# Rotating the first stage's queries and keys on VectorE, and planning with newly read durations

## The chip, the cores and the metric

The kernel runs on one core of one Trainium2 chip. The metric is the device time of one execution in microseconds (us). A core has five engines that run side by side and meet only at semaphores: TensorE (PE in the profile; PEld is its weight load), VectorE (DVE), ScalarE (ACT), GpSimd (POOL) and SyncE (SP), which here issues every DMA.

## What is computed

Two layers over four sequences of 1024 tokens with 256 features each. Every layer normalises its input and adds an attention (16 heads of 16 features) and a feed-forward part to it. Only the first layer's attention rotates its queries and keys, and only that rotation is moved by the change.

```python
x = L0_attn_x                                   # (4, 1024, 256) float32
xn = layernorm(x)
x = x + L0_attn(xn) + L0_ffn(xn)
xn = layernorm(x)
x = x + L1_attn(xn) + L1_ffn(xn)

# L0_attn: causal, softmax(Q K^T / 4) V, heads of 16
Q, K, V = (proj(W, b) for W, b in ((Wq, bq), (Wk, bk), (Wv, bv)))
Q = Q * cos + rotate_half(Q) * sin              # the rotation
K = K * cos + rotate_half(K) * sin
# L0_ffn: router over 32 slots, top 2, softmax gates, rank-16 expert matrices
# L1_attn: no rotation, masked scores are zeros that stay in the softmax
# L1_ffn: layernorm, sign of the weight, scale, gamma, beta
```

## The kernel before, in words

**Stages.** The kernel works through eight stages `(sequence, layer)`, in the order (0,0) (1,0) (0,1) (1,1) (2,0) (3,0) (2,1) (3,1). While the attention of stage k runs, the preparation of stage k+1 (normalisation, transposes, projections, gating, feed-forward) is threaded into it. Before stage 0 there is nothing to thread into, so the first 107 us are a lead-in.

**Attention.** A stage has four groups of four heads. For a group, TensorE first makes all score blocks once for their row maxima: 38 units, each into one of four PSUM banks `WB`, and VectorE reduces each unit (`row_maxima`, line 1049). `split_maxima` turns the maxima into bf16 parts, a transpose and a DMA send them into the query stack `QS`. Then TensorE makes the scores again, with the maxima subtracted by extra rows (`scores`, lines 1236 and 1239), into three banks `ST`; ScalarE takes the exponential (line 816); TensorE multiplies by the values (line 1258). The scores use bf16 stacks `QS` and `KS`: each projected value is split into three bf16 parts, and twelve DMAs for each half of the heads put them in place (line 570).

**Projection and rotation.** Queries and keys of a stage come in eight chunks of 128 features by 512 tokens (`chunk`: kind, half of the heads, half of the tokens); chunks 0 to 3 are the first eight heads, 4 to 7 the others. In a first-layer stage a chunk is rotated in one of two ways:

- on VectorE (`projected` of `dve`, lines 950 to 954): two instructions write bank times sin with halves exchanged into `rope_b`, one multiplies the bank by cos, one adds. Before, this is so for chunks 0 to 3 of stage 0.
- on ScalarE and GpSimd (the list `ROTATED`): ScalarE copies the bank with its halves exchanged (`halves_exchanged`, two instructions, line 748) and straight (`projected` of `act`, line 732); GpSimd multiplies by sin, multiplies by cos and subtracts (`rotate`, lines 656, 657, 660). Before, this is so for chunks 4 to 7 of stage 0 and all chunks of the other first-layer stages.

After it, ScalarE and GpSimd split the chunk into parts in turns (`first`, `rest`, `second`, `third`: lines 782, 665, 787, 672). For chunk 4 the first of these waits until the first half's stacks have landed.

**Other steps of a first-layer stage.** Router, gating (`gating`, lines 971 to 1006: a chain of small VectorE instructions, each waiting for the one before; `moe` 1 is the prefix sum of line 983, five adds; one exponential on ScalarE before the last part), hidden units (`hU`, line 1015, eight a stage, each followed by a transpose `gT` and a product `ffn`), values (`v`, line 1041), biases on GpSimd (line 647).

**Order.** No engine chooses at run time: each runs a list that a planner (`plan`, `run_plan`) wrote out. A step has an engine, a planned cost in ns, a due time, the steps it waits for, and a lag until its readers see it. `run_plan` places again and again the step with the earliest possible start over all engines; on one engine, steps of equal start go by due time. Two rules tie the engines together: TensorE fills the four `WB` banks in a ring, so a fill waits until the bank four fills back is empty; and VectorE and ScalarE each empty their banks in the order in which TensorE filled them. A step that TensorE fills inherits the waits of the step that empties it, except those on a swap or a split. Due times come from `lead` = 95 us and phases of 215 and 175 us; the maxima of the first head group have 20 us, the hidden units of stage 0 from 34 us on, the chunks 4 to 7 of stage 0 from 47.5 us on, its values 90.7 us.

Of the kernel before, what the change touches and what calls it, by code (L numbers as in the profile page):

```python
# [84 lines left out]

ROTATED = [(k, c) for k, (_, l) in enumerate(STAGES) if l == 0 for c in range(NW) if k or c >= NW // 2]

# [9 lines left out]
def plan():  # L97
# [4 lines left out]
    def job(eng, step, cost, due, after, lag=60.0):  # L102
        jobs[eng, step] = (cost, due, after, lag)
# [21 lines left out]
    for k, (b, l) in enumerate(STAGES):  # L125
# [11 lines left out]
        for i in range(4):  # L137
            src = [("sp", ("load", k))] if l == 0 else [("dve", ("wo", old, i))]
            job("dve", ("stats", k, i), 850, at(0.01 * i), src)
        job("dve", ("aggr", k), 1500 + 600 * l, at(0.04), [("dve", ("stats", k, i)) for i in range(4)]  # L140
# [4 lines left out]
        for i in range(4):  # L145
            prev = [("pe", ("xT", k, i - 2))] if i >= 2 else []

            gone = []
            if k:
                gone = [("pe", ("v", k - 1, 3)), ("pe", ("qk", k - 1, NW - 1)), ("pe", ("ffn", k - 1, 3))]  # L150
                gone += [("pe", ("hU", k - 1, NT - 1)), ("pe", ("router", k - 1))] if STAGES[k - 1][1] == 0 else []
            if old >= 0:
                prev = prev + [("dve", ("wo", old, 3))]
            job("dve", ("norm", k, i), 820, at(0.05 + 0.01 * i), [("dve", ("root", k))] + prev)
            job("pe", ("xT", k, i), 460, at(0.05 + 0.01 * i), [("dve", ("norm", k, i))] + gone, PE_LAG)
            job("act", ("xT", k, i), ac(512), at(0.05 + 0.01 * i), [("pe", ("xT", k, i))])
# [3 lines left out]
        for c in range(NW):  # L160
# [6 lines left out]
            if (k, c) in ROTATED:  # L167
                i = ROTATED.index((k, c))
                used = [("pool", ("rope",) + ROTATED[i - 1])] if i else [("dve", ("qk", 0, NW // 2 - 1))]
                job("act", ("swap", k, c, 0), 690, due, [("pe", ("qk", k, c))] + used)  # L170
                job("act", ("swap", k, c, 1), 690, due, [("pe", ("qk", k, c))] + used)
                job("act", ("qk", k, c), 690, due, [("act", ("swap", k, c, i)) for i in range(2)] + slot)
                job("pool", ("rope", k, c), 3850, due, [done])
                done = ("pool", ("rope", k, c))
            else:
                job(done[0], done[1], 3100 if l == 0 else ac(512), due, [("pe", ("qk", k, c))] + slot)
            job("act", ("first", k, c), 640, due, [done] + land)
# [13 lines left out]
        if l == 0:  # L191
# [4 lines left out]
            held = [("dve", ("hU", j, NT - 1)) for j in range(k) if STAGES[j][1] == 0][-1:]  # L196
            for j, cost in enumerate((3400, 2400, 3150)):
                job("dve", ("moe", k, j), cost, at(0.24 + 0.03 * j), [done] + held)
                done = ("dve", ("moe", k, j))
            job("act", ("moe", k), 500, at(0.3), [done])  # L200
            job("dve", ("moe", k, 3), 4500, at(0.33), [("act", ("moe", k)), ("dve", ("gate",))])
            for n in range(NT):
# [28 lines left out]
        for g in range(NG):  # L231
            gs = t0 + g * tg
            turn = (k, g - 1) if g else ((k - 1, NG - 1) if k else None)
            for i, (seg, qb, j, n, wd, diag) in enumerate(MAXU):
                due = gs - 1.4 * tg + 0.8 * tg * i / NMX if k or g else 20e3 + i
                job("pe", ("max", k, g, i), mm(n * wd, 1) + 60 * n * diag, due, [("sp", ("stack", k, g // 2, NSTACK - 1))]
                    + ([("pe", ("max",) + turn + (NMX - 1,))] if turn else []), PE_LAG)
                before = ("rows", k, g - 1) if g else (("rows", k - 1, NG - 1) if k else None)
                job("dve", ("max", k, g, i), n * wd / 0.96 + 125, due, [("pe", ("max", k, g, i))]
                    + ([("dve", ("split",) + before[1:])] if before else []))  # L240
            last = [("dve", ("max", k, g, i)) for i in range(NMX)]
            job("dve", ("split", k, g), 1400 + 750 * l, gs - 0.2 * tg, last + ([("act", before)] if before else [])
                + ([("pool", ("ev", past[-1], g))] if l and past else []))
# [12 lines left out]
            for u, (half, kb, j, n, w) in enumerate(EXPU):  # L256
# [15 lines left out]
                free += [("act", ("exp", o // NEX // NG, o // NEX % NG, o % NEX)) for o in last_u]  # L272
                job("act", ("exp", k, g, u), ac(n * w), due, [("pe", ("st", k, g, u))] + free)

# [13 lines left out]
            for t in range(2):  # L288
# [5 lines left out]
                gone = [("pe", ("aT", k - 1, 2 * t + i)) for i in range(2)] if k and g == 0 else []  # L294
                job("dve", ("out", k, g, t), 1250 + 1000 * l, due, [("pe", ("out", k, g, t))] + gone
                    + ([("pool", ("ev", k, g))] if l else []))
# [102 lines left out]
def build(nc, a, out):  # L399
    ctx = ExitStack()  # L400
    with ctx:
# [302 lines left out]
        def _(act):  # L704
# [32 lines left out]
            def halves_exchanged(k, c, part):  # L737
# [3 lines left out]
                if i:  # L741
                    act.wait_ge(rotated, i)
                else:
                    act.wait_ge(*empty(("qk", 0, NW // 2 - 1)))
                    act.wait_ge(w_in["first"], W_IN["first"])
# [592 lines left out]
```

## Time and profile before

| what | us |
|---|---|
| median of three runs | 1519.29 |
| lowest and highest run | 1517.33, 1524.02 |
| the profiled execution, whole | 1520.53 |
| its span, first to last instruction | 1518.4 |
| TensorE busy in the span | 1450.5 |
| VectorE busy | 1066.4 |
| ScalarE busy | 916.9 |
| GpSimd busy | 336.6 |

The profile is of one execution. A busy TensorE is not one at its peak: its matmuls are pipelined and their ends are modelled, and its clock is granted at one of two levels, 1.2 or 2.4 GHz (0.50 or 1.00 in the profile's rows). Idle time of an engine that nothing waits for costs nothing.

### The profile page before, as it was taken

To read this page: it belongs to the slowest core of one execution; us is meant where nothing else is said; L and a number is where in the kernel's file an instruction comes from. 1 tells how busy PE (TensorE), PEld (TensorE's weight loads), DVE (VectorE), ACT (ScalarE), POOL (GpSimd) and SP (SyncE) were. 2 spreads that over 40 slices of the span, in tenths; PEclk is the share of its full clock that TensorE was granted. 3 is DMA by queue.
4 is the path that set the end of the run, shared out by engine and by line. 5 is a ranking of instruction groups with operands and counts; after the bars stand their busy time and mean duration, and the time that the engine had idled before them with its cause. 6 is when DMAs were issued, how large, how long until landed. Compare 5 with 4: busy or idle time off the path is not lost.

```text
span 1518.4 us, 27171 instructions
## 1 busy us (share of the span) xinstructions
PE 1450.5 (96%) x10398; PEld 814.2 (54%) x10398; DVE 1066.4 (70%) x2434; ACT 916.9 (60%) x1761; POOL 336.6 (22%) x303
## 2 busy tenths in 40 slices
PE   6799999999999999998999989999999999999997
PEld 4365455655457554654555645556554655457444
DVE  6957865778686778578667687477777678785851
ACT  3546656466665756566565565754757576664674
POOL 5333333030202202125140053500302130201000
PEclk9699999999999999999999999999999999999999
DMA  7221030300303030410300502103030300303000
GB/s 216 56 53 33 2 84 2 73 14 2 85 4 82 2 85 2 99 43 1 85 2 5 137 1 53 33 2 84 2 85 2 84 2 2 85 14 100 2 2 28
DMA packets 44096, 66.29 MB, mean 44 GB/s; under 512 B 7328, under 2 KB 18880, under 8 KB 43968
## 3 DMA queue, kind: packets, MB, share of 16 engines
q1 hardware_dynamic: 43968, 64.56, 17.8%
q8 instruction: 83, 1.36, 0.4%
q14 instruction: 45, 0.37, 0.1%
HBM read 9.23 MB, written 4.19 MB: 9 GB/s over the span
## 4 chain that ended last, share of the span: by engine, by line
PE 83%; DVE 9%; ACT 5%; issue 2%; POOL 1%; DMA 0%; ACTq 0%; DVEq 0%
PE WB L1111 25%; PE O L1258 16%; PE WB L1211 16%; PE ST L1236 14%; PE ST L1239 4%; PE WB L1214 3%; ACT PT L816 3%; DVE mxa L1049 2%; PE WB L1266 2%; DVE suffix L983 1%; PE WB L1136 1%; PE WB L1177 1%; DVE mxb L1049 1%; PE WB L1274 1%; DVE attn L1083 1%
## 5 line engine op out<-in xcount | busy, mean ns | idle before, releaser
L816 ACT ACTIVATE PT<-ST 128x512 f32<-128x512 f32 (+1 forms) x1216 | 625.0, 581 | 269.1 <-PE ST L1239 218.7
L1049 DVE TENSOR_REDUCE mxa<-WB 128x1 f32<-128x512 f32 (+3 forms) x864 | 528.4, 663 | 155.3 <-PE WB L1214 99.8
L1236 PE MATMUL ST<-QS,KS 99*128 99x512 bf16 (+3 forms) x1536 | 432.8, 329 | 18.8 <-ACT PT L816 14.2
L1211 PE MATMUL WB<-KS,QS 96*128 96x512 bf16 (+3 forms) x1536 | 432.1, 332 | 8.7 <-ACT proj L732 3.7
L1258 PE MATMUL O<-PT,Vaug 128*17 128x512 f32 (+3 forms) x3072 | 285.0, 489 | 4.7 <-ACT PT L816 4.0
L1049 DVE TENSOR_REDUCE mxb<-WB 128x1 f32<-128x384 f32 (+3 forms) x352 | 212.9, 635 | 48.1 <-PE WB L1214 47.6
L1236 PEld LDWEIGHTS ST<-QS,KS 99*128 99x128 bf16 x1536 | 146.7, 98 | 171.8 <-ACT PT L816 65.5
L1211 PEld LDWEIGHTS WB<-KS,QS 96*128 96x128 bf16 x1536 | 146.8, 98 | 145.7 <-DVE mxa L1049 31.5
L1214 PE MATMUL WB<-negmask,identb 128*128 128x128 bf16 x1024 | 198.9, 221 | 0.0
L1239 PE MATMUL ST<-negmaskT,identb 128*128 128x128 bf16 x1024 | 198.0, 220 | 0.0
L1258 PEld LDWEIGHTS O<-PT,Vaug 128*17 128x17 f32 x3072 | 70.4, 96 | 155.7 <-issue 102.4
L1214 PEld LDWEIGHTS WB<-negmask,identb 128*128 128x128 bf16 x1024 | 101.1, 99 | 32.3 <-issue 7.3
L665 POOL TENSOR_TENSOR proj<-proj,parts 128x512 f32<-128x512 f32 x60 | 69.2, 1157 | 216.8 <-ACT parts L782 216.8
L1239 PEld LDWEIGHTS ST<-negmaskT,identb 128*128 128x128 bf16 x1024 | 100.6, 98 | 28.3 <-issue 1.5
L647 POOL TENSOR_TENSOR x<-x,brow 128x512 f32<-128x512 f32 x32 | 42.1, 1314 | 311.5 <-DVE xn L932 311.5
L672 POOL TENSOR_TENSOR parts<-proj,parts 128x512 bf16<-128x512 f32 x60 | 69.5, 1162 | 49.3 <-ACT parts L787 49.3
L694 POOL TENSOR_TENSOR ev<-later_v,e_all 128x544 f32<-128x544 f32 x16 | 17.8, 1111 | 267.5 <-DVE attn L1083 219.8
L1111 PE MATMUL WB<-xT,w_k 128*128 128x512 f32 x128 | 65.5, 636 | 9.3 <-DVE Vaug L1041 8.8
L1111 PE MATMUL WB<-xT,w_q 128*128 128x512 f32 x128 | 62.1, 608 | 2.3 <-DVE mxa L1049 1.2
L1111 PE MATMUL WB<-w_u,xT 128*128 128x512 f32 x128 | 61.7, 607 | 0.0
L1111 PE MATMUL WB<-w_v,ghT 128*128 128x256 f32 x256 | 61.7, 384 | 0.0
L1111 PE MATMUL WB<-w_o,xn 128*128 128x256 f32 x256 | 60.6, 385 | 0.1
(148 smaller groups left out, 1440.0 us busy)
## 6 DMA issues: line engine op xcount, KB each, us to landing
QS<-parts SPq DMA_DIRECT2D x96, 256.0 KB, 4.5
KS<-parts SPq DMA_DIRECT2D x96, 256.0 KB, 4.6
x<-in_x SPq DMA_DIRECT2D x4, 1024.0 KB, 5.6
out<-x SPq DMA_DIRECT2D x8, 512.0 KB, 3.0
QS<-nmT SPq DMA_DIRECT2D x32, 24.0 KB
w_q<-in_w_q SPq DMA_DIRECT2D x2, 256.0 KB, 6.0
w_k<-in_w_k SPq DMA_DIRECT2D x2, 256.0 KB, 6.0
cos<-in_cos SPq DMA_DIRECT2D x1, 512.0 KB, 5.4
```

What stands on the lines that cost most here:

```text
L647: pool.tensor_tensor(xs, xs, row, ALU.add).then_inc(biased.sem, 1)
L665: pool.tensor_tensor(unit_slot(k, c), unit_slot(k, c), parts[:, 0, kind, hf * BANK:(hf + 1) * BANK], ALU.subtract).then_inc(rest1.sem, 1)
L672: pool.tensor_tensor(parts[:, 2, kind, tok], unit_slot(k, c), parts[:, 1, kind, tok], ALU.subtract).then_inc(part3.sem, 1)
L816: act.activation(PT[:, q % PT_SLOTS, j:j + n, 0:wd], src, ACT.Exp, scale=float(SCALE[STAGES[k][1]])).then_inc(exp_done.sem, 1)
L1049: dve.tensor_reduce(dst, bank, AX.X, ALU.max).then_inc(emptied, 1)
L1111: mm = pe.matmul(dst, lhsT, rhs, start=(i == 0), stop=(i == len(pairs) - 1))
L1211: mm = pe.matmul(bank[:, q * wd:(q + 1) * wd], QS[0:KR, h + qb * P:h + (qb + 1) * P], KS[0:KR, h + seg * BANK:h + seg * BANK + wd], start= ...
L1214: mm = pe.matmul(bank[:, (q + 1) * wd - P:(q + 1) * wd], identb[:, :], negmask[:, :], start=False, stop=True)
L1236: mm = pe.matmul(ST[:, o + i * wd:o + (i + 1) * wd], KS[0:KM, h + kb * P:h + (kb + 1) * P], QS[0:KM, h + q0:h + q0 + wd], start=True, stop ...
L1239: mm = pe.matmul(ST[:, o + i * wd:o + i * wd + P], identb[:, :], negmaskT[:, :], start=False, stop=True)
L1258: mm = pe.matmul(O[32 * j:32 * j + VA, BANK - cols:BANK], Vaug[:, kb, h * VA:(h + 1) * VA], PT[:, slot, j, 0:cols], start=(kb == 0), stop= ...
L1266: mm = pe.transpose(bank[:, n * P:(n + 1) * P], OT[:, t, n * P:(n + 1) * P], ident[:, :])
```

## The change

`ROTATED` loses chunks 4 to 7 of stage 0: VectorE rotates them, straight from the bank, as it does chunks 0 to 3. With that ScalarE's three and GpSimd's three instructions for each of the four go away; the other first-layer stages keep theirs. The first rotation on GpSimd is now chunk 0 of stage 1, so the wait that keeps it off `rope_b` until VectorE is done names the last chunk of stage 0. Besides, eleven planned durations and two lags are replaced; this changes no instruction, only the order that the planner writes out.

```diff
-ROTATED = [(k, c) for k, (_, l) in enumerate(STAGES) if l == 0 for c in range(NW) if k or c >= NW // 2]
+ROTATED = [(k, c) for k, (_, l) in enumerate(STAGES) if l == 0 and k for c in range(NW)]
...
-            job("dve", ("stats", k, i), 850, at(0.01 * i), src)
+            job("dve", ("stats", k, i), 740, at(0.01 * i), src)
...
-            job("dve", ("norm", k, i), 820, at(0.05 + 0.01 * i), [("dve", ("root", k))] + prev)
+            job("dve", ("norm", k, i), 1080, at(0.05 + 0.01 * i), [("dve", ("root", k))] + prev)
...
-                used = [("pool", ("rope",) + ROTATED[i - 1])] if i else [("dve", ("qk", 0, NW // 2 - 1))]
+                used = [("pool", ("rope",) + ROTATED[i - 1])] if i else [("dve", ("qk", 0, NW - 1))]
...
-                job(done[0], done[1], 3100 if l == 0 else ac(512), due, [("pe", ("qk", k, c))] + slot)
+                job(done[0], done[1], 3020 if l == 0 else ac(512), due, [("pe", ("qk", k, c))] + slot)
...
-            for j, cost in enumerate((3400, 2400, 3150)):
+            for j, cost in enumerate((3000, 2400, 2600)):
...
-            job("dve", ("moe", k, 3), 4500, at(0.33), [("act", ("moe", k)), ("dve", ("gate",))])
+            job("dve", ("moe", k, 3), 3500, at(0.33), [("act", ("moe", k)), ("dve", ("gate",))])
...
-                job("dve", ("max", k, g, i), n * wd / 0.96 + 125, due, [("pe", ("max", k, g, i))]
-                    + ([("dve", ("split",) + before[1:])] if before else []))
+                job("dve", ("max", k, g, i), n * wd / 0.96 + 100, due, [("pe", ("max", k, g, i))]
+                    + ([("dve", ("split",) + before[1:])] if before else []), 90.0)
...
-            job("dve", ("split", k, g), 1400 + 750 * l, gs - 0.2 * tg, last + ([("act", before)] if before else [])
+            job("dve", ("split", k, g), 1200 + 250 * l, gs - 0.2 * tg, last + ([("act", before)] if before else [])
...
-                job("act", ("exp", k, g, u), ac(n * w), due, [("pe", ("st", k, g, u))] + free)
+                job("act", ("exp", k, g, u), ac(n * w) - 55, due, [("pe", ("st", k, g, u))] + free, 115.0)
...
-                job("dve", ("out", k, g, t), 1250 + 1000 * l, due, [("pe", ("out", k, g, t))] + gone
+                job("dve", ("out", k, g, t), 950 + 1050 * l, due, [("pe", ("out", k, g, t))] + gone
...
-                    act.wait_ge(*empty(("qk", 0, NW // 2 - 1)))
+                    act.wait_ge(*empty(("qk", 0, NW - 1)))
```

The lag of a step is 60 ns unless it is given; where 90.0 and 115.0 stand now, 60 stood.

## Rows read from the trace of the kernel before

**Rows 1.** The page's busy time of each engine, share of the span, instructions.

```profile
PE 1450.5 (96%) x10398; PEld 814.2 (54%) x10398; DVE 1066.4 (70%) x2434; ACT 916.9 (60%) x1761; POOL 336.6 (22%) x303
```

**Rows 2.** Windows: stretch, length, busy PE, PEld, DVE, ACT, POOL, granted clock, DMA.

```profile
0.00:80.00 80.00, 56.49 (x216) 30.28 (x216) 65.89 (x145) 34.50 (x45) 31.43 (x40) 0.83 0.46 129
80.00:107.00 27.00, 27.00 (x123) 18.14 (x122) 13.33 (x37) 12.16 (x19) 14.46 (x12) 1.00 0.07 18
...
140.00:215.00 75.00, 71.47 (x509) 39.36 (x508) 55.34 (x121) 43.25 (x83) 23.82 (x20) 0.98 0.20 43
...
640.00:720.00 80.00, 73.44 (x500) 40.01 (x497) 59.98 (x146) 51.71 (x100) 32.10 (x27) 0.96 0.08 28
...
885.00:925.00 40.00, 34.97 (x230) 17.58 (x229) 34.10 (x76) 26.23 (x50) 23.59 (x20) 0.96 0.00 1
```

**Rows 3.** Timeline of VectorE in the lead-in: start, duration, instructions merged.

```profile
18.89 1.51 DVE L950 SCALAR_TENSOR_TENSOR rope_b<-WB,bcol,sin 64x512 f32<-64x512 f32 x2
...
31.26 0.41 DVE L961 COPY suffix<-WB 128x256 f32<-128x256 f32 x1
...
34.09 1.24 DVE L977 TENSOR_TENSOR rc<-top 128x8 f32<-128x8 f32 x1
...
35.70 1.13 DVE L979 COPY suffix<-suffix 128x256 f32<-128x256 f32 x1
36.87 6.05 DVE L983 TENSOR_TENSOR suffix<-suffix 128x256 f32<-128x256 f32 x5
...
53.86 8.52 DVE L1049 TENSOR_REDUCE mxa<-WB 128x4 f32<-128x512 f32 x15
...
73.12 2.47 DVE L1049 TENSOR_REDUCE mxb<-WB 128x1 f32<-128x512 f32 x4
```

**Rows 4.** Timeline of TensorE: start, duration; in brackets idle before, releaser.

```profile
45.68 3.78 PE L1111 MATMUL WB<-xT,w_k 128*128 128x512 f32 x4 [8.84 <-DVE Vaug L1041]
49.25 3.96 PE L1111 MATMUL WB<-w_u,xT 128*128 128x512 f32 x8
...
73.86 1.97 PE L1177 MATMUL WB<-ident,gh 128*128 128x128 f32 x8
...
89.50 3.60 PE L1111 MATMUL WB<-w_u,xT 128*128 128x512 f32 x8
...
107.62 0.38 PE L1236 MATMUL ST<-QS,KS 99*128 99x512 bf16 x1
```

**Rows 5.** Windows of TensorE alone: stretch, length, busy, granted clock, DMA.

```profile
51.00:52.00 1.00, 1.00 (x4) 1.00 0.00 0
62.00:64.00 2.00, 2.00 (x7) 0.50 0.00 0
78.00:79.00 1.00, 1.00 (x5) 1.00 0.06 16
```

**Rows 6.** Single gating lines over the whole span: shortest, median, longest in ns.

```profile
L983 DVE TENSOR_TENSOR suffix<-suffix x20: 417/536/1407, 36.9 to 903.0; 128x256 f32<-128x256 f32 x20
...
L977 DVE TENSOR_TENSOR rc<-top x4: 158/165/1243, 34.1 to 892.4; 128x8 f32<-128x8 f32 x4
...
L979 DVE COPY suffix<-suffix x4: 294/713/1174, 35.7 to 893.0; 128x256 f32<-128x256 f32 x4
...
L1003 DVE TENSOR_TENSOR suffix<-r,awb x4: 424/425/1423, 47.8 to 915.3; 128x256 f32<-128x256 f32 x4
```

**Rows 7.** Timeline of GpSimd beside the gating.

```profile
37.91 1.45 POOL L656 TENSOR_TENSOR rope_b<-rope_b,sin 128x512 f32<-128x512 f32 x1
```

**Rows 8.** Groups by line, VectorE, 75.5 to 107 us: count, busy us, mean ns.

```profile
L1015 DVE TENSOR_TENSOR gh<-WB,r 128x512 f32<-128x512 f32 x6 | 4.1, 691 | 7.1 <-PE WB L1111 7.1
...
L892 DVE BATCH_NORM_STATS2 stats<-x 128x6 f32<-128x256 f32 x4 | 1.5, 412 | 0.0
```

**Rows 9.** Groups by line over the span: count, busy us, mean ns, idle before.

```profile
L748 ACT ACTIVATE rope_b<-WB,bcol 64x512 f32<-64x512 f32 x56 | 38.2, 682 | 30.8 <-PE WB L1111 30.2
...
L656 POOL TENSOR_TENSOR rope_b<-rope_b,sin 128x512 f32<-128x512 f32 x28 | 35.7, 1276 | 109.7 <-ACT proj L732 109.7
```

## The prediction

> **What bounds the kernel now.** I read the busy shares first, then the stages in windows, then the first 110 us engine by engine, because the diff's only change of work lies there. TensorE is busy for 1450.5 of 1518.4 us [rows 1]; so the time is TensorE's work, plus what it waits, plus what it loses at a low clock. The windows tell where that is [rows 2]: in the first 80 us TensorE is busy for 56.5 (23.5 idle), from 80 to 107 it never rests (27.00 of 27), and of the 44 us that are idle later (1438.4 less 1450.5 - 56.5) three stretches, 140 to 215, 640 to 720 and 885 to 925 us, hold 3.5 + 6.6 + 5.0 = 15.1. These three are where the first-layer steps (rotation on GpSimd, gating) run beside the attention of another stage. Their granted clock is 0.98, 0.96 and 0.96, which loses another 75 x 0.02 + 80 x 0.04 + 40 x 0.04 = 6.3 us. So 21.4 us there is all that better ordering could win in them.
>
> In the first 80 us VectorE is the busier engine: 65.9 against 56.5 [rows 2]. Its queue reads as follows [rows 3]: four rotations from 18.89 to 31.26 (3.09 us each), then the router copy and the gating, then from 53.86 the 38 row maxima of the first head group, back to back until 73.12 + 2.47 = 75.6. TensorE waits for it twice. It stands still for 8.84 us until 45.68, because the next bank is the second value projection's and VectorE empties that one only in the middle of the gating; and from 53 to 73.86 it is paced by the maxima, 21.7 us for what needs less [rows 4]. That the rows show it as busy there says little: at 62 to 64 us it is granted 0.50 (1.2 GHz) and still keeps up with VectorE; it was at 1.00 (2.4 GHz) at 51 and is again at 78 us, behind the dense work that sets in at 73.86 [rows 5]. From 73.86 on everything that is not yet done is paid by TensorE. That point, and what is done by then, is what the lead-in part of the change must be judged by.
>
> **The change part by part.** *The order of the lead-in.* The planner takes, for each engine, the step that can start first, then the one that is due first. Projection 4 now depends only on xT and a free bank, so by the planner's costs it can start behind projection 3 (at 26.4 us of the plan, added up), ahead of the router, which waits for the second wave of weights (0.6 + 6.5 + 4.5 + 8.0 + 9.0 = 28.6); projection 5 follows at 28.2, still ahead. VectorE empties banks in the order in which they are filled, so it rotates chunks 4 and 5 at once behind chunk 3 and the router copy comes behind both. Added ahead of the gating: 2 x 3.09 = 6.2 us [rows 3]. Queued behind that on VectorE are the router copy, the values' banks, the gating and the maxima, and TensorE waits for all of these.
>
> *What comes back.* In before, the gating runs beside the GpSimd rotation of chunk 4. The five prefix-sum adds take 6.05 us [rows 3]; the shortest of this line takes 0.42 us, the longest 1.41 [rows 6], and GpSimd's multiply beside them takes 1.45 [rows 7]. With GpSimd idle they need 5 x 0.42 plus the small gaps of the chain, some 2.25: 3.8 us back. The comparison at 34.09 takes 1.24 instead of 0.16, the copy at 35.70 takes 1.13 instead of 0.29 [rows 3, 6], beside other GpSimd work that is over before the gating's new place: 1.9 more. Together 5.7. Against it, the split of chunks 4 and 5 into bf16 parts will start on GpSimd at about 48 us, beside the last part of the gating; one collision there costs what it cost another add, 1.42 instead of 0.42 [rows 6], so 1.0. I take one; between none and three.
>
> *The maxima.* The first two hidden-layer units (hU) run ahead of the maxima in before. Now the gating ends after the stacks have landed, and the maxima, due at 20 us in the plan against 34 for hU, go first. So two evacuations of 0.69 and two pairs of statistics of 2 x 0.41 leave VectorE's queue ahead of the maxima: 1.38 + 1.64 = 3.0 [rows 8]. The first maximum moves by 6.2 - 5.7 + 1.0 - 3.0 = -1.5 us, to about 52.4; the block is as long as before, and TensorE leaves it at 73.86 - 1.5 = 72.4. But it has not done the two hU, which are 3.6 us at the full clock [rows 4]. Lead-in: 3.6 - 1.5 = +2.1 us. The climb of the clock behind the block costs the same in both. Bounds: -2.5 if the hU hide in the gaps of the maxima block and nothing collides; the upper one is below.
>
> *Chunks 6 and 7.* They are filled once the maxima are out and cost VectorE another 6.2 us, and the 3.0 us moved behind the block come on top: 9.2. Between 80 and 107 VectorE is busy for 13.33 of 27 us [rows 2], so 13.7 are free: I cost this at nothing. The cover is a TensorE that always has another bank to fill; four banks hold three more fills of some 1.8 us while VectorE is in one rotation of 3.1. If that cover is gone, it costs 6.2, and the lead-in is +2.1 + 6.2 = +8.3: the upper bound.
>
> *What GpSimd and ScalarE lose.* ScalarE drops 4 x 3 instructions of 0.68 [rows 9], 8 us, GpSimd 4 x 3 of about 1.28 [rows 9], 15 us. I cost both at nothing: the second heads' stacks that they lead to are not read before the third head group, and the first scores start only at 107.62 [rows 4], when TensorE has been full for 27 us. The twelve stack DMAs of chunks 4 to 7 keep their place behind chunk 7; the sends behind them on SP's queue have that same slack.
>
> *The new planned durations.* Apart from the lead-in they move no work, only its order. Exponentials become 55 ns cheaper but keep their planned delay to the reader (-55 + 55), maxima 25 ns cheaper with 30 more delay; normalisation dearer; gating, splits and outputs cheaper. Where TensorE is full, every ready step ties on its start and the due time decides, and due times are unchanged; so between 215 and 640 us, for example, I expect the old order shifted. Only the three stretches above can react, with 21.4 us at stake. Bounds: half of it won (-10.7) or, by as many new waits, a tenth lost (+2.1). No row shows the new order; I take a tenth won, -2.1: nearer to nothing, because due times go on deciding wherever TensorE is full.
>
> **The sum.** +2.1 - 2.1 = 0. The profiled execution took 1520.53 us (span 1518.4, 2.1 around it), 1.2 above the median of the runs; against the median 1519.29 the forecast is 1519.3, say 1519.
>
> **The rivals.** *The three stretches fill up (faster).* For it: VectorE is busy for 34.1 of 40 us in the last of them [rows 2], and a plan that knows its steps to be shorter can space them so that TensorE waits less and its clock stays up. Against: the gating beside GpSimd's rotation keeps its planned 2.4 us there for the prefix sums, and the rows show that it takes more. Half of 21.4: 1519.3 + 2.1 - 10.7 = 1510.7.
>
> *VectorE becomes the bound until the second head group (slower).* Place: 75 to 107 us. Price: 6.2 us, if rotations 6 and 7 hold up hidden-layer evacuations for which TensorE has no other bank: 1519.3 + 8.3 = 1527.6. It decides from the point at which VectorE is asked for more than the 27 us; 13.33 + 9.2 = 22.5 speaks against, the in-order banks speak for it. The Trainium skill (Perfetto Trace Analysis, section Identifying the Most-Contended Engine) holds that occupancy is a fair measure for VectorE and that matmul busy time is not one for TensorE; by that, the engine loaded here is the contended one and its added work shows in full, which is this rival. The trace agrees with it for the first 80 us, where TensorE counts as busy while the maxima pace it, and not for 80 to 107.
>
> *The gating doesn't get its time back.* If GpSimd's subtractions of chunks 0 to 3 are still under way beside the gating, or those of chunk 4 come sooner, the 5.7 us stay: 1519.3 + 2.1 + 5.7 = 1527.1. Against it: GpSimd's last work for chunks 0 to 3 ends before 37.91, where its rotation begins [rows 7], and the gating begins after 38.
>
> **How the numbers follow.** Forecast 0.58, stretches filled 0.20, VectorE bound 0.15, no relief 0.07. A measurement of this kernel tells about 0.5% from no change, 7.6 us: below 1511.7 is faster, above 1526.9 slower. So faster 0.20, same 0.58, slower 0.22. The range takes the forecast with both its bounds and reaches into the rivals: down to 1519.3 - 9 = 1510 and up to 1519.3 + 8.3 + 1 = 1529. The forecast's own range is 1514 to 1525.
>
> **What would show it.** Right: VectorE's rotations run without a break until about 37.5 us; the five adds together take under 2.6 us; the first maximum at about 52.4 and TensorE out of the block at about 72.4, both hU behind it; 27 of 27 us busy up to 107; the three stretches within some 2 us of the old idle time. Wrong: hU ahead of the maxima; TensorE waiting for VectorE between 75 and 107; granted clock above 0.50 in most of the maxima block; or the three stretches losing or gaining over 5 us, in which case the durations and not the rotation made the result.

## The result and the profile after

| | before | after |
|---|---|---|
| median of 20 runs, us | 1520.80 | 1523.97 |
| lowest to highest, us | 1516.40 to 1524.43 | 1517.18 to 1528.21 |
| profiled execution: time, span, us | 1520.53, 1518.4 | 1523.99, 1522.3 |

The ratio after/before is 1.0021, with a 95% interval from 1.0012 to 1.0031. The change costs 3.2 us. That lies within the range and within the half per cent that the prediction took as the limit of a measurement. But twenty runs a side resolve more: the interval leaves out 1, so the time did change. The forecast was no change, so the 3.2 us have to be explained.

**Total work is the same.** This is the busy line of the page, after (answers [rows 1]): VectorE has 16 instructions more, ScalarE and GpSimd 12 each fewer, as the change says, and TensorE is busy for 6.1 us more with the same 10398 matmuls: it ran longer at the low clock (mean granted clock 0.979, before 0.984).

```profile
PE 1456.6 (96%) x10398; PEld 817.4 (54%) x10398; DVE 1067.5 (70%) x2450; ACT 907.5 (60%) x1749; POOL 321.0 (21%) x291
```

**The lead-in.** VectorE's timeline of after (start, duration, instructions merged; answers [rows 3]):

```profile
19.24 1.51 DVE L950 SCALAR_TENSOR_TENSOR rope_b<-WB,bcol,sin 64x512 f32<-64x512 f32 x2 [1.06 <-PE WB L1111]
...
37.28 0.69 DVE L954 TENSOR_TENSOR proj<-WB,rope_b 128x512 f32<-128x512 f32 x1
37.88 0.41 DVE L961 COPY suffix<-WB 128x256 f32<-128x256 f32 x1
...
41.44 2.27 DVE L983 TENSOR_TENSOR suffix<-suffix 128x256 f32<-128x256 f32 x5
...
49.71 1.34 DVE L1006 TENSOR_TENSOR r<-r,rc 128x256 f32<-128x256 f32 x1
...
52.42 8.52 DVE L1049 TENSOR_REDUCE mxa<-WB 128x4 f32<-128x512 f32 x15
...
71.68 2.47 DVE L1049 TENSOR_REDUCE mxb<-WB 128x1 f32<-128x512 f32 x4
```

Six rotations in one piece until 37.97, then the router copy, the five adds in 2.27 instead of 6.05 us, one gating instruction stretched beside GpSimd (L1006), the first maximum at 52.42. TensorE's timeline of after (in brackets the idle time before and what ended it; answers [rows 4]):

```profile
48.94 0.27 PE L1211 MATMUL WB<-KS,QS 96*128 96x128 bf16 x1 [6.24 <-DMA QS<-parts]
...
72.42 5.38 PE L1111 MATMUL WB<-w_u,xT 128*128 128x512 f32 x8
77.64 0.60 PE L1177 MATMUL WB<-ident,gh 128*128 128x128 f32 x4
78.07 1.88 PE L1111 MATMUL WB<-xT,w_q 128*128 128x512 f32 x4
...
83.08 1.99 PE L1111 MATMUL WB<-w_v,ghT 128*128 128x256 f32 x8 [0.85 <-DVE proj L954]
```

TensorE leaves the block of maxima at 72.42 with the two hidden-layer units still to do, and at 83.08 it waits 0.85 us behind VectorE's rotation of chunk 6 (80.00 to 83.03), a wait that before does not have (27.00 of 27 busy [rows 2]).

**The rest of the span.** Windows (stretch, length, busy PE, PEld, DVE, ACT, POOL, granted clock, DMA share and rate), after; answers [rows 2]:

```profile
0.00:80.00 80.00, 59.23 (x204) 31.36 (x205) 65.55 (x151) 29.37 (x38) 23.25 (x34) 0.77 0.44 129
80.00:107.00 27.00, 26.15 (x124) 17.87 (x123) 18.46 (x44) 9.83 (x16) 7.26 (x6) 1.00 0.42 91
...
140.00:215.00 75.00, 70.44 (x514) 38.49 (x512) 56.66 (x125) 45.26 (x86) 26.82 (x22) 1.00 0.19 40
215.00:640.00 425.00, 417.40 (x3093) 234.98 (x3090) 297.73 (x674) 262.80 (x516) 77.15 (x68) 0.99 0.17 37
640.00:720.00 80.00, 74.09 (x499) 42.07 (x498) 57.26 (x140) 50.83 (x97) 29.87 (x27) 0.94 0.14 39
720.00:885.00 165.00, 160.33 (x1131) 90.61 (x1127) 117.37 (x277) 94.77 (x183) 34.95 (x30) 1.00 0.22 53
885.00:925.00 40.00, 38.35 (x278) 19.79 (x271) 33.21 (x78) 31.10 (x58) 24.18 (x20) 1.00 0.00 1
```

The two stretches of before that its rows did not show:

```profile
215.00:640.00 425.00, 416.65 (x3104) 236.50 (x3102) 302.13 (x685) 265.38 (x520) 81.67 (x74) 1.00 0.17 39
...
720.00:885.00 165.00, 162.16 (x1157) 92.27 (x1157) 116.48 (x271) 95.54 (x182) 32.14 (x28) 1.00 0.22 53
```

The last stretch is nearly filled now: idle 5.03 to 1.65 us, clock 0.96 to 1.00. But from 720 to 885 TensorE idles 4.67 instead of 2.84 us, and from 215 to 640 it has lost a hundredth of its clock, up to some 4 us.

Windows with fixed edges hold other work in each kernel, so I also compared equal work. In each trace I added up, in order of time, what the matmuls cost by their columns at the full clock (1303.0 us in each of these kernels), and noted how much later than before each kernel gets to the same sum. These are the lags in us behind before, at times of before; the last column is the difference of the spans. E1 to e9 are the experiments below (e8, which has additional matmuls, is left out).

| kernel | 80 | 107 | 140 | 215 | 640 | 720 | 885 | 925 | 1500 | end |
|---|---|---|---|---|---|---|---|---|---|---|
| after | 3.1 | 2.9 | 3.3 | 3.1 | 4.7 | 5.9 | 7.3 | 2.4 | 2.3 | 3.9 |
| e1, rotation alone | 7.2 | 7.2 | 7.7 | 7.7 | 7.4 | 4.3 | 4.3 | 4.4 | 4.4 | 6.1 |
| e2, durations alone | 1.5 | 1.2 | 1.6 | 2.3 | 4.2 | 4.9 | 6.3 | 3.6 | 2.8 | 4.2 |
| e3, projections 4 and 5 late | 1.7 | 2.4 | 2.8 | 2.6 | 4.5 | 5.7 | 7.1 | 2.4 | 2.5 | 3.8 |
| e4, maxima woven | -4.0 | -2.0 | -1.5 | -2.1 | 2.0 | 2.7 | 4.1 | 1.3 | 1.1 | 1.8 |
| e5, before, maxima woven | -0.3 | 0.2 | 0.2 | -1.5 | -1.2 | -4.3 | -4.3 | -4.3 | -4.5 | -4.4 |
| e6, old split duration | 3.4 | 3.5 | 4.1 | 10.7 | 12.2 | 11.9 | 11.7 | 6.2 | 4.2 | 4.8 |
| e7, e4 and e6 together | -3.1 | -1.1 | -0.7 | -1.1 | -0.4 | -0.9 | -2.7 | -6.4 | -9.1 | -7.8 |
| e9, e7 with GpSimd | -3.2 | -3.1 | -2.7 | -3.6 | -2.0 | -1.8 | -1.5 | -7.0 | -6.0 | -5.3 |

Read the first line: 2.9 us are lost by 107 us, 4.4 more between 107 and 885, 4.9 come back in the 40 us up to 925, and 1.6 are lost in the tail behind 1500 us. Each line is one execution, and executions of one kernel differ by several us (after's twenty by up to 11), so a step of 1 us far from the lead-in says little by itself. The reference is one execution too: e1 and e5, which behind 130 us have the order of before, both gain 3.1 on it between 640 and 720.

The tail shows what such a step can be. The last 16 matmuls of L1111, before and then after:

```profile
1509.79 4.23 PE L1111 MATMUL WB<-w_o,xn 128*128 128x256 f32 x16
```

```profile
1512.10 5.74 PE L1111 MATMUL WB<-w_o,xn 128*128 128x256 f32 x16
```

They take 1.5 us longer, behind the same wait of 1.8 us, and the granted clock of the last 20 us is 0.83 for before's 0.90. E1, with the old durations, loses 1.7 in the tail at the same 0.83. So the tail's 1.6 are clock, and nothing ties them to the new durations.

### The profile page after: what moved, and what is told of

Read it like the earlier page. It is cut to its first block, busy times and chain, and to the rows that moved or that the text cites. A ratio compares the mean times of both kernels' runs of the same rounds, so it can differ in the third digit from the quotient of the medians.

```text
span 1522.3 us, 27159 instructions
## 1 busy us (share of the span) xinstructions
PE 1456.6 (96%) x10398; PEld 817.4 (54%) x10398; DVE 1067.5 (70%) x2450; ACT 907.5 (60%) x1749; POOL 321.0 (21%) x291
## 4 chain that ended last, share of the span: by engine, by line
PE 83%; DVE 11%; ACT 4%; issue 1%; DMA 0%; DVEq 0%; ACTq 0%
PE WB L1111 24%; PE O L1258 17%; PE WB L1211 16%; PE ST L1236 15%; PE ST L1239 4%; PE WB L1214 3%; ACT PT L816 2%; DVE mxa L1049 2%; DVE mxb L1049 2%; PE WB L1266 1%; PE WB L1136 1%; PE WB L1274 1%; DVE suffix L983 1%; PE WB L1177 1%; DVE attn L1083 1%
## 5 line engine op out<-in xcount | busy, mean ns | idle before, releaser
L1211 PE MATMUL WB<-KS,QS 96*128 96x512 bf16 (+3 forms) x1536 | 436.8, 334 | 13.9 <-DMA QS<-parts 6.2
L1111 PE MATMUL WB<-w_u,xT 128*128 128x512 f32 x128 | 62.6, 614 | 2.2 <-DVE mxb L1049 2.2
L1111 PE MATMUL WB<-xT,w_k 128*128 128x512 f32 x128 | 62.6, 612 | 1.5 <-DVE attn L1083 1.5
L1111 PE MATMUL WB<-w_v,ghT 128*128 128x256 f32 x256 | 62.4, 386 | 1.3 <-DVE proj L954 0.9
L1111 PE MATMUL WB<-xT,w_q 128*128 128x512 f32 x128 | 63.0, 616 | 0.5 <-DVE x L1030 0.5
L1111 PE MATMUL WB<-w_o,xn 128*128 128x256 f32 x256 | 62.1, 392 | 0.0
```

The source lines that it names most:

```text
L1111: mm = pe.matmul(dst, lhsT, rhs, start=(i == 0), stop=(i == len(pairs) - 1))
L1211: mm = pe.matmul(bank[:, q * wd:(q + 1) * wd], QS[0:KR, h + qb * P:h + (qb + 1) * P], KS[0:KR, h + seg * BANK:h + seg * BANK + wd], start= ...
```

## The experiments

The theory: the lead-in costs some 3 us, and the new durations repair the rotation's order there while they lose elsewhere. The rivals: the rotation alone makes the result; the durations alone make it; the low clock in the block of maxima makes it. Each comparison is with runs of before on the same chip.

**E1, the rotation without the new durations.** Before, with the change's three lines on who rotates:

```diff
-ROTATED = [(k, c) for k, (_, l) in enumerate(STAGES) if l == 0 for c in range(NW) if k or c >= NW // 2]
+ROTATED = [(k, c) for k, (_, l) in enumerate(STAGES) if l == 0 and k for c in range(NW)]
...
-                used = [("pool", ("rope",) + ROTATED[i - 1])] if i else [("dve", ("qk", 0, NW // 2 - 1))]
+                used = [("pool", ("rope",) + ROTATED[i - 1])] if i else [("dve", ("qk", 0, NW - 1))]
...
-                    act.wait_ge(*empty(("qk", 0, NW // 2 - 1)))
+                    act.wait_ge(*empty(("qk", 0, NW - 1)))
```

> The rotation of chunks 4 to 7 of stage 0 goes to VectorE, the planned durations stay as before. The trace of the changed kernel reaches the work that the kernel before has done at 80 us 3.1 us later, and at the end it is 2 to 4 us behind. Lead-in theory (the rotation makes the loss, in the first 80 us): 2.5 to 4 us slower than before, first maximum at about 52.4 us, TensorE out of the first block of maxima at about 72.4, both first hidden units behind it and at the low clock. Duration theory (the new order of the later stages makes it): within 1 us of before, although the lead-in looks the same.

Measured: 1525.75 us, ratio 1.0040 (1.0028 to 1.0053), 6 us slower, more than either theory had. The loss is all in the lead-in: the lag is 7.2 at 80 us and between 7.2 and 7.9 from there to 660; TensorE's order behind the lead-in is that of before. VectorE's timeline of e1:

```profile
46.80 1.41 DVE L1041 TENSOR_TENSOR Vaug<-WB,brow 128x256 f32<-128x256 f32 x4
48.98 0.42 DVE L997 TENSOR_REDUCE rc<-r 128x8 f32<-128x256 f32 x1 [0.78 <-ACT r L791]
...
50.79 1.24 DVE L1002 TENSOR_TENSOR r<-r,rc 128x256 f32<-128x256 f32 x1
52.06 1.26 DVE L1003 TENSOR_TENSOR suffix<-r,awb 128x256 f32<-128x256 f32 x1
...
53.81 0.55 DVE L1005 TENSOR_SCALAR rc<-rc 128x8 f32<-128x8 f32 x1
...
55.52 8.52 DVE L1049 TENSOR_REDUCE mxa<-WB 128x4 f32<-128x512 f32 x15
```

With the old durations the emptying of two value banks (1.41) goes ahead of the last gating part, VectorE waits 0.78 for ScalarE's exponential, and three gating instructions, not one, meet GpSimd's split. The first maximum comes at 55.52, and TensorE's timeline of e1 has the rest of the lag:

```profile
75.52 5.01 PE L1111 MATMUL WB<-w_u,xT 128*128 128x512 f32 x8
...
85.37 3.72 PE L1111 MATMUL WB<-w_v,ghT 128*128 128x256 f32 x16 [2.19 <-DVE proj L954]
```

Out of the block 1.66 later than before (73.86 [rows 4]), a hidden-layer pair of 3.45 behind it, 2.19 behind the rotation of chunk 6: 7.3, and the measured lag is 7.2. So the rotation alone is not worth the result either: the new durations take 4 us of it back inside the lead-in.

**E2, the new durations without the rotation.** After, with the three lines of e1 as before has them.

> The new planned durations, with chunks 4 to 7 of stage 0 rotated on GpSimd as before. Lead-in theory: within 1.5 us of before; hidden units 0 and 1 ahead of the maxima, prefix sums at about 6 us beside GpSimd. Duration theory: 2.5 to 4 us slower. My forecast had these durations at 2 us faster.

Measured: 1522.69 us, 1.0014 (1.0004 to 1.0024). The durations, which were to win 2 us, cost 2 (0.6 to 3.6). In the trace 1.2 of that lies ahead of 107 us. The lag grows from 1.2 at 107 to 6.3 at 885 and falls to 3.6 at 925: the shape of after without its rotation. E1's 6.1 and e2's 2.1 do not add up to after's 3.2, because both parts order the same lead-in.

**E3, chunks 4 and 5 later.** After, with these two projections held until VectorE has emptied the first hidden-layer pair:

```diff
-            job("pe", ("qk", k, c), mm(1024, 4) + 60, due, [("act", ("xT", k, 2 * hf + 1)), ("sp", ("weights", 0))], PE_LAG)
+            job("pe", ("qk", k, c), mm(1024, 4) + 60, due, [("act", ("xT", k, 2 * hf + 1)), ("sp", ("weights", 0))]
+                + ([("dve", ("hU", 0, 1))] if k == 0 and ot else []), PE_LAG)
```

> The changed kernel, but the fills of chunks 4 to 7 of stage 0 are ordered behind the second hidden unit, so that VectorE rotates them when the first maxima are out and not ahead of the gating. If the place of the rotation and not its engine costs the time: gating from 31 us, prefix sums under 2.6 us with no GpSimd beside them or up to 3.5 beside the last subtractions, hidden units 0 and 1 done before the stacks land at about 48 us, first maximum at 48 to 50, and 4 to 6 us faster than the changed kernel, so 1 to 3 us faster than before. If VectorE is simply overloaded until the second head group, the rotations cost the same there: within 1 us of the changed kernel.

Measured: 1522.10 us, 1.0011 (0.9996 to 1.0025), not to be told from after; 4 to 6 us less was expected if the place costs the time. The first maximum comes at 52.48, not at 48 to 50: the gating starts earlier, but meets GpSimd again (five adds 3.21 us, the comparison 1.23), and the pair's evacuations are back ahead of the maxima. TensorE leaves the block at 72.48, as in after, with the hidden-layer pair done, but now projections 4 and 5 stand behind it (2 x 4 matmuls of 128x512, the same work as the pair). The lag at 107 is 2.4 for 2.9. So it made little difference which 3.45 us of TensorE work were left behind the block; that they were left is what cost.

**E4, the maxima woven.** After, with the due times of the first group's maxima spread out, so that other units go between them:

```diff
-                due = gs - 1.4 * tg + 0.8 * tg * i / NMX if k or g else 20e3 + i
+                due = gs - 1.4 * tg + 0.8 * tg * i / NMX if k or g else 30e3 + 0.5e3 * i
```

> The changed kernel, but the first head group's maxima of stage 0 are due at 30 us plus 0.5 us each in the plan instead of 20 us, so that hidden units, their transposes and products are threaded between them. If TensorE's loss in the lead-in is that it is paced by VectorE at a low clock through a solid block of maxima: TensorE does some 8 us of other work within the block, and the kernel is 4 to 8 us faster than the changed one. If VectorE is what binds until 107 us, threading only moves the wait: within 1.5 us of the changed kernel.

Measured: 1522.27 us, 1.0009 (0.9995 to 1.0024). The lead-in improves by 4.9 us against after (lag -2.0 at 107): TensorE does hidden-layer units inside the block, as here at 54.73 and 65.32 (timeline of TensorE, e4), while VectorE works off full banks:

```profile
54.73 2.84 PE L1111 MATMUL WB<-w_u,xT 128*128 128x512 f32 x4
57.41 0.38 PE L1211 MATMUL WB<-KS,QS 96*128 96x512 bf16 x1
...
65.32 1.98 PE L1111 MATMUL WB<-w_u,xT 128*128 128x512 f32 x4
```

But 6.1 us are lost between 107 and 885, more than in after, and little of the gain is left: the interval overlaps that of after, where 4 to 8 us were expected.

**E5, the same edit on before.**

> The kernel before (chunks 4 to 7 of stage 0 on GpSimd, old planned durations), with only the first head group's maxima of stage 0 due at 30 us plus 0.5 us each instead of 20 us. TensorE's order differs from before in the lead-in alone. If the lead-in is bound by TensorE standing paced beside VectorE in the block of maxima, threading the hidden units into it gains there what it gained in the changed kernel (5 us by 107 us), and since the later order is unchanged the gain stays to the end: 3 to 6 us faster than before, the lag against before constant from 120 us on. If gains in the lead-in are given back later, within 1.5 us of before.

Measured: 1517.51 us, 0.9985 (0.9974 to 0.9997). None of its gain shows in the lead-in (lag 0.2 at 107, where 5 us were expected): the pair of hidden-layer units runs ahead of the block as in before, and for some 4.3 us of transposes and products done inside it the block ends 5.3 us later (79.19 for 73.86 [rows 4]). In its one profile two steps, near 150 and near 700 us, where the order of work is that of before, make the 4.5 us. The first is the clock: from 145 to 155 us it is 0.83 in before and 1.00 in e5. So only the median speaks for this edit, it says 2 us, and where they come from is open.

**E6, the old planned duration of the split.** After, with one line as before has it (a split is the handful of instructions from L1054 to L1065, behind which TensorE's matmul at L1220 waits):

```diff
-            job("dve", ("split", k, g), 1200 + 250 * l, gs - 0.2 * tg, last + ([("act", before)] if before else [])
+            job("dve", ("split", k, g), 1400 + 750 * l, gs - 0.2 * tg, last + ([("act", before)] if before else [])
```

> The changed kernel with one planned duration back at its old value: the split of the maxima, 1400 + 750 in the second layer instead of 1200 + 250. With the new value TensorE comes to the transpose of the maxima parts (line 1220) before they are there: it waits 5.9 us in all behind 107 us, against 2.6 before, the longest 1.8 at 574 us, and the clock falls right behind it. If that shortened duration makes the later loss: line 1220 waits under 3 us in all, and 2 to 4 us faster than the changed kernel. If the exponentials' and maxima's durations make it, or the low clock falls at random: within 1.5 us of the changed kernel.

What made me suspect it are the waits of TensorE behind 107 us (line that waits, what it waits for, us, times, longest). After:

```profile
PE WB L1220 <- DVE nmp L1065: 4.1, 6, 1.3
...
PE WB L1220 <- DVE mxa L1049: 1.8, 1, 1.8
```

Before:

```profile
PE WB L1220 <- DVE x L1030: 2.0, 2, 1.0
...
PE WB L1220 <- DVE mxa L1049: 0.6, 1, 0.6
```

With 0.3 in a third row of after, L1220 waits 6.2 us in after and 2.6 in before. The longest of them is at 576 us; VectorE, GpSimd, TensorE and the windows around it, each from after:

```profile
572.45 0.99 DVE L1054 TENSOR_TENSOR mxa<-mxa,mxb 128x16 f32<-128x16 f32 x1
573.47 1.10 DVE L1058 TENSOR_TENSOR mxa<-mxa,floor 128x32 f32<-128x32 f32 x1
...
575.34 0.19 DVE L1065 TENSOR_TENSOR nmp<-mrest,nmp 128x32 bf16<-128x32 f32 x1
```

```profile
572.24 2.28 POOL L672 TENSOR_TENSOR parts<-proj,parts 128x512 bf16<-128x512 f32 x2
```

```profile
576.19 0.26 PE L1220 MATMUL WB<-identb,nmp 128*96 128x128 bf16 x1 [1.82 <-DVE mxa L1049]
```

```profile
570.00:575.00 5.00, 4.03 (x32) 2.42 (x30) 4.86 (x10) 4.90 (x10) 4.51 (x4) 1.00 0.01 2
575.00:580.00 5.00, 3.40 (x19) 0.72 (x19) 3.70 (x15) 1.84 (x5) 0.00 (x0) 0.76 0.04 8
580.00:585.00 5.00, 5.00 (x27) 2.26 (x23) 2.59 (x6) 1.76 (x4) 0.46 (x1) 0.90 0.00 0
```

The split takes 3.1 us here (572.45 to 575.53), where the one at 443 us takes 1.4 (443.25 to 444.63). The old plan gave it 2.15, the new one 1.45. TensorE, which works in the planned order, stands still for it, and then its granted clock falls to 0.76 in the next 5 us and is 0.90 in the 5 behind that: some 5 x 0.24 + 5 x 0.10 = 1.7 us on top of the wait.

Measured: 1521.14 us, 1.0010 (0.9998 to 1.0022). The waits at L1220 fall to 2.2 us as expected, but the interval overlaps that of after. The stall shown above is not among those that went: 1.3 of its 1.8 us are left, and that split takes 3.2 us in e6, still more than its planned 2.15. In its profile the lag rises by 7.2 between 107 and 215, where the clock is low (140 to 190 us, windows of e6, then of after):

```profile
140.00:190.00 50.00, 45.23 (x282) 23.31 (x283) 36.81 (x82) 27.97 (x53) 21.54 (x18) 0.83 0.00 1
```

```profile
140.00:190.00 50.00, 45.44 (x333) 23.94 (x331) 39.25 (x92) 32.12 (x61) 23.05 (x19) 1.00 0.01 2
```

The clock alone is 50 x 0.17 = 8.5 us there, with the same busy time. So the gain at L1220 is real in the trace, and by itself not shown in the time.

**E7, both: woven maxima and the old split duration.** After with the edits of e4 and e6.

> Both: the changed kernel with the old split duration and with the first maxima threaded. If the two causes stand apart and both hold: 4 to 8 us faster than the changed kernel, 1 to 5 faster than before. If the split duration is not it: like the threaded kernel, 0 to 2 us above before.

Measured: 1512.63 us, 0.9957 (0.9940 to 0.9975): 6.7 us faster than before and the fastest of all. Against e4 (1.0009, up to 1.0024 and down to 0.9995) the intervals do not overlap, and the only difference in the kernels is the split's duration (e1 to e4 ran on one chip, e5 to e7 on another, each beside runs of before). Its lag moves by -1.6 between 107 and 885 where e4's moves by +6.1. The waits at L1220 in e7 are 1.9 us in all (1.3, 0.3 and 0.3). The 1.3 is the stall of 576 us again, with the same clock behind it (TensorE's timeline and TensorE's windows, e7):

```profile
571.82 0.26 PE L1220 MATMUL WB<-identb,nmp 128*96 128x128 bf16 x1 [1.34 <-DVE mxa L1049]
```

```profile
570.00:575.00 5.00, 3.58 (x19) 0.76 0.02 5
575.00:580.00 5.00, 5.00 (x26) 0.90 0.02 3
```

So what the old duration removed are the shorter waits (4.1 us in six of after's), and not this one.

**E8, filling the block.** After, with four more matmuls of 128 columns behind each of the 38 units of the first group's block:

```diff
                 mm.then_inc(bank_full, 1)
+                if k == 0 and g == 0:
+                    for _ in range(4):
+                        pe.matmul(ST[:, 0:P], identb[:, :], identb[:, :], start=True, stop=True)
```

> The changed kernel, plus four extra 128-column bf16 products behind each of the 38 units of the first block of maxima, into a score bank that nothing reads yet; they add work whose result is not used. In the changed kernel TensorE runs at 0.50 through the whole block and the two hidden units behind it take 5.2 us instead of 3.5. If the low clock behind the block is the part of the lead-in that my sum left out: granted clock 1.00 for most of the block, the two hidden units at about 3.6 us, the lag against before at 80 to 107 us at 1 to 2 us instead of 3.1, and 1 to 2 us faster than the changed kernel. If the clock is not it: the hidden units still at over 5 us or the lag unchanged. If the filler itself gets in the way, the block ends later than 72.4.

Windows of e8, then of after:

```profile
55.00:60.00 5.00, 5.00 (x58) 3.85 (x57) 4.79 (x9) 0.00 (x0) 0.00 (x0) 0.92 0.00 0
60.00:80.00 20.00, 20.00 (x161) 12.52 (x159) 19.81 (x41) 0.87 (x2) 0.00 (x0) 1.00 0.00 1
```

```profile
55.00:60.00 5.00, 5.00 (x20) 1.99 (x19) 5.00 (x10) 0.00 (x0) 0.00 (x0) 0.50 0.00 0
60.00:80.00 20.00, 20.00 (x57) 6.66 (x55) 18.35 (x39) 0.60 (x1) 0.00 (x0) 0.60 0.00 0
```

Measured: 1521.98 us, 1.0008 (0.9993 to 1.0022). The clock is at 2.4 GHz through nearly all of the block, the hidden-layer pair behind it takes 3.54 instead of 5.22 us (72.98 to 76.52), but the block ends 0.56 later; the next fill starts 1.1 us earlier than in after (76.96 for 78.07). The wait behind chunk 6 is 0.86, as before. The low clock is therefore worth about 1 us of after's lead-in. Before pays the same climb: its units from 73.86 to 78.17 take 4.31 us for some 2.6 at the full clock, 1.7 more, as the pair does here (5.22 for 3.54). So it is not the cause. Without the filler's own columns the lag is 2.0 at 80 and 1.8 at 107.

**E9, e7 with chunks 4 to 7 on GpSimd again.** The three lines of e1 turned back in e7.

> The fastest version so far (changed kernel, old split duration, first maxima threaded), but chunks 4 to 7 of stage 0 rotated on GpSimd as before. If the rotation on VectorE costs time in itself, by its place ahead of the maxima: 1 to 4 us faster than that version. If its cost came only through the solid block of maxima, or if the GpSimd rotation's hold on the gating (prefix sums 6 us instead of 2.3) costs as much: within 1.5 us of it.

Measured: 1514.77 us, 0.9969 (0.9957 to 0.9980). Its interval overlaps that of e7: once the block is woven and the split has its old duration, it makes no difference that these runs could show which engine rotates the four chunks.

## Why the prediction was wrong, point by point

**The order of the lead-in, what comes back, the maxima: right.** Forecast: rotations until about 37.5, adds under 2.6 us, one collision with GpSimd, first maximum at 52.4, TensorE out of the block at 72.4 with both hU behind it. Measured: 37.97, 2.27, one (1.34 for 0.42), 52.42, 72.42, both behind. E1 shows what the steps rest on without saying so: the order was read from the new plan, and with the old durations the same rotation ends in a first maximum 3.1 us later. The part that was booked as the rotation's is the rotation's with the new durations in hand.

**The hU pair behind the block, +3.6: right.** -1.44 for the earlier end and 3.45 for the pair give 2.0 for the +2.1 that was forecast (the climb of the clock was the same in both, as assumed). The clock lay low in the block, as foreseen (0.50 from 55 to 60 us), and e8 shows that this costs about 1 us. E3 confirms the term from the other side.

**Chunks 6 and 7 at nothing: wrong by 0.9.** VectorE had the time (18.46 of 27 us between 80 and 107), but TensorE takes its banks in order and waited 0.85 at 83.08 for the first of the two rotations; the second was hidden. -1.44 + 3.45 + 0.85 = 2.9, the lag at 107. This was the rival "VectorE becomes the bound until the second head group", at a seventh of its price, and a sign of being wrong that the prediction had named: TensorE waiting for VectorE between 75 and 107. A free share of the window was the wrong measure of the cover; the right one was where the bank that VectorE is slow with stands in TensorE's order. The Trainium skill (Perfetto Trace Analysis, section Identifying the Most-Contended Engine), which the prediction weighed, takes occupancy as a fair measure of how close VectorE is to its limit; here VectorE is occupied for 68% of the window and still made TensorE wait, which its occupancy does not show.

**The new planned durations, -2.1: the step that failed.** Two parts of it.

First, its argument: "where TensorE is full, every ready step ties on its start and the due time decides", so the old order would only be shifted between 215 and 640 us, and only three stretches could react. E1 shows what a shifted old order looks like: a lag that moves by 0.4 us in 500 (7.7 at 140, 7.9 at most, 7.4 at 660). In after and e2 the lag moves everywhere. Compared matmul by matmul, TensorE's list in after differs from before's at 3493 of 10398 places, the last at 1466 us; in e1 it differs at 302, all ahead of 130 us. So the due times did not keep the order where TensorE is full. The waits at L1220 are the plainest case: a split of the second layer that is planned 0.7 us shorter is called for earlier by TensorE, full or not.

Second, the sizes. By equal work after won more in the three stretches than was forecast: -0.2, +1.2 and -4.9, together -3.9 for -2.1. But it lost 1.6 from 215 to 640, 1.4 from 720 to 885 and 1.6 in the tail, 4.6 in all, where I had booked nothing. The sum: 2.9 + 0.3 (107 to 140) - 3.9 + 4.6 = 3.9, the difference of the spans. That is +1.0 behind 107 us where -2.1 was forecast, and without the tail's 1.6 of clock it is -0.6. The medians say it better: 3.2 less the 2.9 of the lead-in is +0.3, and with the interval of the ratio -1.1 to +1.8. So the forecast gain of 2.1 did not come, though the term lies inside its bounds (-10.7 to +2.1); whether the durations lose or win a little behind the lead-in of this kernel is not shown. That term is 2.4 of the 3.2 us, the wait behind chunk 6 the other 0.8.

**What of this is shown.** That the durations cost time in the kernel before is shown by e2's interval, in the lead-in and behind it together; with the rotation they win 4.3 us ahead of 107 (e1 against after). That the split's duration matters is shown on top of the woven block (e4 against e7); on top of after it is not shown (e6). That it works by the waits at L1220 is argued: they fell by 4.7 us from e4 (6.6) to e7 (1.9), but a changed duration reorders all that follows.

Behind 204 us the kernels have three orders of TensorE's matmuls and no more: that of before, e1 and e5; that of after, e2, e3, e4 and e8; and that of e6, e7 and e9. So within a group what differs behind 204 us is the execution and not the plan. The ratio in us less the lag at 107, a rough estimate of what a kernel loses behind the lead-in against before (each from one trace, give or take some 2 us), is -1.1 and -2.5 for e1 and e5; +0.3, +0.9, -0.7, +3.4 and -0.6 for the second group in the order above; and -2.0, -5.4 and -1.6 for the third. No kernel with all the new durations won the 2.1 there, and the three with the old split duration are the lowest but for e5.

Why the old split duration and the woven block together win 10 us on after (1.0021 to 0.9957), when either alone gives some 2 (to 1.0010 and 1.0009), is open: e6 lost 8.5 us to a low clock between 140 and 190 us that e7 (0.97 there) and after (1.00) do not have, and no run tells what sets it. The other durations (norm, gating, outputs, exponentials, maxima) were not tried one by one, so which of them wins the 4.9 us up to 925 stays open too.

**The rivals.** The stretches filling up (1510.7) happened in one of them, 885 to 925, and was paid back elsewhere. No relief: excluded by the five adds.

## What to carry to other kernels

A planned duration is not only a measurement: where one engine works in a fixed order, it is the point at which that engine will stand and wait, so a step that others can stretch (3.1 us beside GpSimd for a step that else takes 1.4) is not well planned at its unstretched time: with 1.45 us TensorE waited 6.2 us for it in all, with 2.15 it waited 2.2. What that is worth in time was clear only together with the woven block. Moving work around a stage whose pace another engine sets won nothing as long as the same amount of the bound engine's work was left behind it (e3); putting that work inside the stage, between the paced units, won 4.9 us there in the changed kernel (e4), and nothing in the one before (e5), where other work had to go in. When two edits share one planned order, measure each alone and both together: here 6.1 and 2.1 us made 3.2, and two edits of some 2 us each, which the intervals could not tell from none, made 10.

## What the runs showed of the hardware

**VectorE beside GpSimd waits for instruction ends.** At 572 us two GpSimd instructions of 1.14 each end at 573.38 and 574.52; the two short VectorE instructions beside them (0.17 and 0.19 at 443 us) end at 573.44 and 574.57, each 0.05 us behind one of those ends, and take 0.99 and 1.10. So the length of a collision is what is left of GpSimd's instruction, not a share of VectorE's own. The rest behind GpSimd's end goes by VectorE's shape: over the traces of before, after, e1, e6 and e7 the stretched instructions with two inputs end 0.03 to 0.05 us behind a GpSimd end at 128x16 and 128x32, and 0.28 to 0.29 us behind one at 128x256 (some 50 of these). The Trainium skill (SBUF — State Buffer, section SBUF: two separate sides) describes the port pair that the two engines share as an exclusive lock that is held for a whole instruction; the trace agrees here. The prediction's price of 1.0 us for one collision was right (1.34 - 0.42 = 0.92), and its number was set by the order of VectorE's queue: one in after, three in e1.

**Runs follow the granted clock.** Over the 20 runs of after the clock, averaged over the span, goes from 0.977 (1527.87 and 1528.21 us) to 0.986 (1518.11). The kernels differ in it too: its median is 0.983 for before, 0.9795 for after, 0.985 for e7. But that is no measure of their times: in the profiles most of the step from before to after lies in the first 80 us (0.83 to 0.77), where VectorE sets the pace, and e8, which only fills that block, has 0.985 and 1521.98 us. The stall at 576 us was paid twice, once as the wait and once as the clock behind it.
